# V projected three turns ahead, a new order in the first and the last turn, and the output bias added tile by tile

**Profile.** How to read it: one execution, slowest core, us unless ns; L and a number is a source line. 1 busy time by engine, 2 the same in 40 slices (tenths; PEclk the granted TensorE clock), 3 DMA queues, 4 the chain that set the end, 5 groups by cost and what they waited for, 6 DMA issues and landing times.

```text
span 212.4 us, 4545 instructions
## 1 busy us (share of the span) xinstructions
PE 180.8 (85%) x1754; PEld 132.9 (63%) x1754; DVE 138.6 (65%) x325; ACT 80.8 (38%) x174; POOL 78.3 (37%) x96
## 2 busy tenths in 40 slices
PE   0899879288994999999999999898687859689993
PEld 0567535155782788788788787676375655448751
DVE  6124897982876588588588588649759612566463
ACT  2213323211671268268258258551273513112100
POOL 7302998560056002982601601600602550004640
PEclk9999969976997999999999999999999969999999
DMA  5946376672000844672664670569310526610201
GB/s 181 249 109 158 91 157 178 141 196 56 0 3 1 205 97 147 145 210 86 133 168 142 144 216 27 134 193 303 101 40 1 173 71 163 189 37 9 82 27 40
DMA packets 26477, 25.51 MB, mean 120 GB/s; under 512 B 9613, under 2 KB 24857, under 8 KB 26456
## 3 DMA queue, kind: packets, MB, share of 16 engines
q1 hardware_dynamic: 24754, 22.60, 40.7%
q0 software_dynamic: 864, 2.07, 3.2%
q10 hardware_dynamic: 838, 0.55, 0.8%
HBM read 8.36 MB, written 5.06 MB: 63 GB/s over the span
## 4 chain that ended last, share of the span: by engine, by line
PE 74%; DVE 16%; DMA 3%; issue 2%; ACT 2%; POOL 0%; SPq 0%; DVEq 0%; POOLq 0%
PE pj L436 12%; PE pv L514 10%; PE sT L499 9%; PE sc L471 9%; PE pj L457 9%; DVE nmax L955 5%; PE sc L695 4%; PE misc L528 4%; DMA ctx_sb<-in_ctxT 3%; PE pj L679 3%; PE pj L445 3%; DVE xn L918 2%; PE sc L457 2%; PE sT L695 2%; DVE mparts L962 1%
## 5 line engine op out<-in xcount | busy, mean ns | idle before, releaser
L955 DVE TENSOR_REDUCE nmax<-sc 112x1 f32<-112x375 f32 x128 | 67.1, 542 | 28.3 <-PE sc L471 25.7
L793 ACT ACTIVATE prob<-sT 125x448 f32<-125x448 f32 x96 | 49.9, 544 | 60.0 <-PE sT L499 59.6
L471 PE MATMUL sc<-k,q 126*112 126x375 bf16 x128 | 41.5, 342 | 9.8 <-DVE nmax L955 9.1
L499 PEld LDWEIGHTS sT<-q,k 128*125 128x125 bf16 x384 | 32.1, 139 | 8.0 <-issue 3.1
L1226 POOL TENSOR_SCALAR ve<-mv 112x1 f32<-112x1 f32 (+2 forms) x11 | 2.7, 249 | 91.2 <-DVE mv L1024 78.4
L499 PE MATMUL sT<-q,k 128*125 128x112 bf16 x384 | 35.0, 225 | 0.9 <-ACT prob L793 0.7
L436 PE MATMUL pj<-ctx_sb,wk_sb 128*128 128x375 f32 x64 | 29.3, 592 | 6.8 <-DMA ctx_sb<-in_ctxT 6.8
L471 PEld LDWEIGHTS sc<-k,q 126*112 126x112 bf16 x128 | 16.4, 132 | 18.9 <-DVE nmax L955 15.2
L457 PE MATMUL pj<-wv_sb,ctx_sb 128*125 128x256 f32 x84 | 23.2, 408 | 0.0
L514 PE MATMUL pv<-prob,v_sb 125*32 125x112 f32 x768 | 22.7, 269 | 0.0
L436 PEld LDWEIGHTS pj<-ctx_sb,wk_sb 128*128 128x128 f32 x64 | 14.3, 233 | 13.2 <-issue 8.4
(11 more groups left out here) (148 smaller groups left out, 243.2 us busy)
## 6 DMA issues: line engine op xcount, KB each, us to landing
k<-parts_k SPq DMA_DIRECT2D x42, 187.5 KB, 2.9
q<-parts_q SPq DMA_DIRECT2D x45, 56.0 KB, 2.4
ctx_sb<-in_ctxT SPq DMA_DIRECT2D x8, 281.2 KB, 3.8
wT_sb<-in_wT SPq DMA_DIRECT2D x8, 256.0 KB, 3.1
slots<-xin SPq DMA_DIRECT2D x1, 1799.0 KB, 8.2
k<-parts_k SPq DMA_DIRECT2D x12, 93.8 KB, 2.3
xin<-slots SPq DMA_DIRECT2D x8, 112.9 KB, 2.2
xin<-slots SPq DMA_DIRECT2D x8, 112.0 KB, 2.2
```

What stands on the lines that cost most here:

```text
L471: pe.matmul(sc[i % 2][0:NQ, 0:NK], q6[0:MAXROW, b % RING, h, :], k6[0:MAXROW, b % RING, h, :], start=True, stop=True).then_inc(s_sc, 1)
L499: mm = pe.matmul(st[n % 2][0:CK, j * NQ:(j + 1) * NQ], k6[:, b % RING, h, c * CK:(c + 1) * CK], q6[:, b % RING, h, :], start=True, stop=True)
L793: nc.scalar.activation(prob[0:CK, n, :], st[n % 2][0:CK, 0:4 * NQ], ACT.Exp, scale=SCALE).then_inc(s_p, 1)
L955: nc.vector.tensor_reduce(nmax[:, h:h + 1], sc[i % 2][0:NQ, 0:NK], axis=AX.X, op=ALU.max, negate=True).then_inc(s_max, 1)
```

**Starting point.**

| | before |
|---|---|
| time, median of 3 runs | 215.04 us (213.04 to 216.35) |
| profiled execution: span | 212.4 us |
| TensorE (PE) busy, 0 to 212.4 us | 180.8 us, 85% |
| VectorE (DVE) busy | 138.6 us, 65% |
| ScalarE (ACT) busy | 80.8 us, 38% |
| GpSimd (POOL) busy | 78.3 us, 37% |
| share of the chain that ended last | PE 74%, DVE 16%, DMA 3% |

**Reference program.**

```python
# x (8, 112, 256), ctx_768 (8, 375, 192); 16 heads of 16; all float32
q = (layernorm(x) @ Wq + bq), k = ctx @ Wk + bk, v = ctx @ Wv + bv    # split into 16 heads
attn = softmax(einsum('bhqd,bhkd->bhqk', q, k) * 16 ** -0.5)
o = einsum('bhqk,bhkd->bhqd', attn, v).reshape(8, 112, 256) @ Wo + bo
x = x + tanh(g_xattn) * o
t = layernorm(x).reshape(896, 256)
probs = softmax(t @ wg)                       # 8 experts
idx = argmax(probs)
mask = one_hot(idx, 8)
loc = cumsum(mask, axis=0) - mask             # place in the expert's list
mask = mask * (loc < 112)                     # 112 places for each expert
gate = sum(probs * mask)
y = gate * (t @ W[idx].T + b[idx])            # tokens past the 112 places get zero
out = x + tanh(g_ffn) * y
```

**Modification.** V of tile t + 3 instead of t + 1 is projected in turn t; V of tiles 1 to 3 is projected in the first turn, through the banks `st[0]` and `pv`. The rings for V and for the context have five and four buffers instead of three, and the loads of context tiles 2 and 3 are issued with the first loads. The first turn is written out. Rows 3 to 7 of the first normalisation and the product `tbo` move from VectorE to GpSimd, and GpSimd adds the output bias tile by tile. The split of the maxima uses another operation. The last turn is written out for each engine, with the routing of tiles 0 to 5 behind its last maximum and the work of tile 7 among the products of the experts.

```diff
+CTX_RING = 4
+V_RING = 5
+VW = HD + 1
+AHEAD = 3
...
         def v_psum01(b):
-            return (sc[0][0:CK, :] if b == 0 else pj[0:CK, 0, :]).rearrange(
+            return (st[0][0:CK, :] if b <= AHEAD else pj[0:CK, 0, :]).rearrange(
                 "p (c h d) -> p c h d", c=2, h=H)
 
         def v_psum2(b):
-            return (sc[1][0:CK, 0:D] if b == 0 else pj[0:CK, 1, 0:D]).rearrange("p (h d) -> p h d", h=H)
-
-
-        XN_TURNS = (((0, 1), st[0]), ((1, 3), misc), ((3, 5), st[0]), ((5, 7), st[1]), ((7, 8), misc))
+            return (pv[0:CK, 0:D] if b <= AHEAD else pj[0:CK, 1, 0:D]).rearrange(
+                "p (h d) -> p h d", h=H)
+
+
+        XN_TURNS = (((0, 1), st[0]), ((1, 3), misc), ((3, 5), misc), ((5, 7), misc), ((7, 8), misc))
...
+            sp.dma_start(wk_sb[:, :, 128:D], wk_v[:, :, 128:D]).then_inc(s_wk2, 16)
+            sp.dma_start(x_sb[:, 1:3, :], x_rows[:, 1:3, :]).then_inc(s_x12, 16)
+            sp.dma_start(wv_sb[:, :, :], wv.rearrange("c p n -> p c n")).then_inc(s_wv, 16)
+            load_ctx(1)
+            sp.dma_start(x_sb[:, 3:B, :], x_rows[:, 3:B, :]).then_inc(s_xrest, 16)
+            load_ctx(2)
+            load_ctx(3)
...
             def project_v(b, n):
+                if n == 0:
+                    pe.wait_ge(s_ctx[b % CTX_RING], 16 * (b // CTX_RING + 1))
+                    if b >= 1:
+
+                        pe.wait_ge(s_ve, 2 * b)
+                    if b > AHEAD:
+                        pe.wait_ge(s_rest, min(2 * b + 1, 2 * B + 1))
                 at = v_psum01(b)[:, n, :, :] if n < 2 else v_psum2(b)
...
             for n in range(NCH):
                 project_v(0, n)
-            pe.wait_ge(s_cones, 2)
+            turn_xn(1)
             project_k(1, 0)
             project_k(1, 1)
-            pe.wait_ge(s_ve, 2)
-
-            for t in range(B):
+            first_scores(0, 2)
+            pe.wait_ge(s_xnTe, 2)
+            project_q(1, 0)
+            project_q(1, 1)
+            first_scores(2, 3)
+            project_v(1, 0)
+            first_scores(3, 4)
+            project_v(1, 1)
+            first_scores(4, 5)
+            project_v(1, 2)
+            first_scores(5, 6)
+            pe.wait_ge(s_cones, 2)
+            project_k(2, 0)
+            first_scores(6, 7)
+            project_k(2, 1)
+            first_scores(7, 8)
+            project_q(2, 0)
+            project_q(2, 1)
+            first_scores(8, 9)
+            project_v(2, 0)
+            first_scores(9, 10)
+            project_v(2, 1)
+            first_scores(10, 11)
+            project_v(2, 2)
+            first_scores(11, 12)
+            turn_xn(2)
+            project_v(3, 0)
+            first_scores(12, 13)
+            turn_xn(3)
+            project_v(3, 1)
+            first_scores(13, 14)
+            project_v(3, 2)
+            first_scores(14, 16)
+            pe.wait_ge(s_xnTe, 4)
+            turn_max(0)
+
+            for t in range(1, LAST):
...
+                    if t + AHEAD < B:
                         for c in range(NCH):
-                            if n == at(V_AT, t)[c]:
-                                project_v(t + 1, c)
+                            if n == V_AT[c]:
+                                project_v(t + AHEAD, c)
...
+            last_scores(0, 2)
+            turned(LAST - 1, 0, 2)
+            last_scores(2, 3)
+            pe.wait_ge(s_x1, LAST - 1)
+            turn_xn2(LAST - 3)
+            turned(LAST - 1, 2, 4)
+            last_scores(3, 4)
+            turned(LAST - 1, 4, 5)
+            last_scores(4, 5)
+            turned(LAST - 1, 5, 6)
+            last_scores(5, 6)
+            logits(LAST - 3)
+            turn_xn2(LAST - 2)
+            turned(LAST - 1, 6, 7)
+            last_scores(6, 7)
+            turned(LAST - 1, 7, 8)
+            last_scores(7, 8)
+            logits(LAST - 2)
+            turned(LAST - 1, 8, 9)
+            half_of_probs_v(LAST - 1, 0)
+            turned(LAST - 1, 9, 10)
+            last_scores(8, 9)
+            turn_last_max(0)
+            turned(LAST - 1, 10, 11)
+            last_scores(9, 10)
+            turned(LAST - 1, 11, 12)
+            last_scores(10, 12)
+            half_of_probs_v(LAST - 1, 1)
+            last_scores(12, 13)
+            turned(LAST, 0, 1)
+            last_scores(13, 14)
+            turned(LAST, 1, 3)
+            last_scores(14, 15)
+            turned(LAST, 3, 4)
+            last_scores(15, 16)
+            turned(LAST, 4, 5)
+            through_wo(LAST - 1)
+            turn_last_max(1)
+            turned(LAST, 5, 6)
 
             def turn_expert(e):
...
+            half_of_probs_v(LAST, 0)
+            turn_xn2(LAST - 1)
+            turned(LAST, HALF, HALF + 2)
+            logits(LAST - 1)
+            pe.wait_ge(s_tri, 2)
+            places(0)
+            turned(LAST, HALF + 2, HALF + 4)
             pe.wait_ge(s_wT, 16 * E)
             pe.wait_ge(s_pick, 1)
-            turn_xn2(LAST - 1)
-            scores_T(LAST, HALF)
-            half_of_probs_v(LAST, 0)
-            logits(LAST - 1)
-            scores_T(LAST, HALF + 1)
             dense(0, 0)
-            scores_T(LAST, HALF + 2)
-            scores_T(LAST, HALF + 3)
+            turned(LAST, HALF + 4, UNITS)
             dense(0, 1)
             places(1)
-            scores_T(LAST, HALF + 4)
-            scores_T(LAST, HALF + 5)
+            half_of_probs_v(LAST, 1)
             dense(0, 2)
-            half_of_probs_v(LAST, 1)
+            pe.wait_ge(s_mix, 1)
+            through_wo(LAST)
             dense(0, 3)
+            turn_xn2(LAST)
             turn_expert(0)
+            logits(LAST)
+            dense(1, 0)
             turn_expert(1)
             product(0)
...
+                if b >= V_RING:
+                    act.wait_ge(s_pv, 2 * (b - V_RING) + 2)
...
+            leave_v01(1)
+            leave_v2(1)
+            act.wait_ge(s_mid, queries_of(1))
+            lay_queries(1, 1)
+            act.wait_ge(s_lo, queries_of(1) - 3)
+            lay_queries(1, 2)
+            leave_hi_k(2)
+            leave_hi_q(2)
+            leave_v01(2)
+            leave_v2(2)
+            leave_mid_k(2)
+            leave_mid_q(2)
+            leave_xnT(2)
+            leave_xnT(3)
+            leave_v01(3)
+            leave_v2(3)
...
-                nc.vector.tensor_copy(mparts[:, 0, :], nmax[:, :]).then_inc(s_mhi, 1)
+                nc.vector.scalar_tensor_tensor(mparts[:, 0, :], nmax[:, :], 1.0, nmax[:, :],
+                                               ALU.mult, ALU.max).then_inc(s_mhi, 1)
...
             dve.wait_ge(s_xrest, 16)
+            take_max(0, 0)
+            take_max(0, 1)
+            rest_of_k(1)
+            rest_of_q(1)
+            take_max(0, 2)
+            take_max(0, 3)
             statistics(3, B)
-
-            for t in range(B):
...
-                        normalise(2, 3, B)
...
-                    if t == 0 and n == 7:
-                        dve.wait_ge(s_tanh, 1)
-                        dve.wait_ge(s_bo, 16)
-                        nc.vector.tensor_scalar(tbo[:, :], bo_sb[:, :], tanh_sb[:, 0:1], None, ALU.mult)\
-                            .then_inc(s_tbo, 1)
...
-                        if n == TOP_AT:
-                            dve.wait_ge(s_eno, 1)
-                            dve.wait_ge(s_token, 1)
-                            top_expert(0)
-                        if n == GATES_AT:
-                            gates(0)
-                            assign(0)
+            last_maxima(0, 8)
+            split_last_max(0)
+            last_maxima(8, 14)
+            normalise_heads(LAST - 1)
+            last_maxima(14, 16)
+            split_last_max(1)
+            add_x(LAST - 1)
+            sums_2(LAST - 1)
+            variance_2(LAST - 1)
+            dve.wait_ge(s_eno, 1)
+            dve.wait_ge(s_token, 1)
+            top_expert(0)
             normalise_2(LAST - 1)
+            gates(0)
+            assign(0)
             top_expert(1)
             gates(1)
             weigh(1)
-            for e in range(6):
-                combine(0, e)
+            combine(0, 0)
+            combine(0, 1)
             normalise_heads(LAST)
-            combine(0, 6)
-            combine(0, 7)
-            result(0)
+            combine(0, 2)
+            combine(0, 3)
             add_x(LAST)
             sums_2(LAST)
             variance_2(LAST)
+            combine(0, 4)
+            combine(0, 5)
+            normalise_2(LAST)
+            combine(0, 6)
+            combine(0, 7)
+            top_expert(2)
+            result(0)
+            gates(2)
...
+            first_rstd(2, 3, B)
+            link(nc.gpsimd.tensor_scalar(minus_mean[:, 3:B], mv1[:, 3:B, 0], -1.0, None, ALU.mult))
+            pool.wait_ge(s_rstd, 3)
+            for b in range(3, B):
+                nc.gpsimd.tensor_scalar(xn[:, b, :], x_sb[:, b, :], minus_mean[:, b:b + 1],
```

(132 more changed lines are left out.)

264 lines of the change are left out of this document (107 added, 157 removed).

**Predicted.** The prediction took TensorE to bound the kernel, its path broken at the start and the end. Its terms, -6.4 - 3.9 + 1.5 - 3.5 = -12.3 us, led to 203 us, range 197 to 209.

**Effect.** Run time went down by 7.0%.

The changed kernel takes 199.48 us (median of 4 runs, 198.03 to 200.48); the kernel before took 214.04 us beside it (4 runs, 212.92 to 216.35). The ratio is 0.9296, interval 0.9215 to 0.9377: faster by about 15 us.

What follows compares the result with a forecast made beforehand.

Steps and rivals of the forecast that it cites:

- waits at the start: First two turns: TensorE's waits for the first split (2.7 us), second split (2.3) and context tile 3 (1.4) go, together 6.4 us.
- V moved ahead: Turns 5 and 6 carry no V, gaining 2.6 and 1.3 us; V of tiles 2 and 3 charges the first turn 1.5.
- reordered end: At the end, other work fills TensorE's waits for tile 6's normalised rows and sums of expert products: 3.5 of 4.5 us gained.
- The charge of 1.5 us in the first turn: First turn: V of tiles 2 and 3 adds 5.2 us, partly filling TensorE's idle time; 1.5 us charged.
- The other side: Strongest rival: V costs its whole 5.2 us in the first turn, later routing makes experts' loads hold TensorE; about 218 us.

**Why the prediction was right, and where its sum was not.**

The prediction was 203 us, between 197 and 209; the kernel takes 199.5 us. It summed removed waits at the start (-6.4 us), V moved ahead (-3.9 and +1.5) and a reordered end (-3.5).

**Main cause.** Two things made the gain. One is that VectorE no longer stands behind GpSimd in the first two turns, nor does work that GpSimd can do: with the old copy, the long addition, the long fill and the normalising and bias product on VectorE put back into the changed kernel it took 207.9 us (ratio to the kernel before 0.963 instead of 0.930, about 7 us of the 15), and TensorE waited 6.6 us for two copies of 112 x 16 values. In the trace 5.4 us of the 7.8 us lost in these two turns are the stands themselves. The other is the rewritten end: with it alone the kernel before took 206.8 us (ratio 0.961, interval 0.951 to 0.970; 5.1 us behind the last split in the traces). How the gain divides between the two is not settled: in the changed kernel's own trace 12.3 of the 14.9 us are there by the fifth turn and only 2.9 us come behind the last split, where the granted clock fell once. Of V three turns ahead, the change's most visible part, no gain is shown.

**The waits at the start.** That GpSimd's addition and fills had to do with the waits for the splits of the maxima was foreseen, but the waits were put in the wrong places. The prediction has TensorE standing 2.7 us for the split of the first turn; that wait lies in the second turn, and for the first turn's split TensorE did not wait, as it was still at work on V. The 2.3 us that it gave to the second split are a wait for a maximum in the first turn, before either split. All three waits of its 6.4 us are gone in the changed kernel, and so are the other waits for maxima in the first turn, 5.7 us in all with the 2.3; a new one of 1.4 us stands before the first turn's split. That putting the old instructions back costs about the same, 5.8 to 7.1 us by the ratios, is in part luck. In the old order, exchanging the split's operation alone gave 2.8 us and shortening GpSimd's instructions alone 3.6 us; in the trace of the latter all of it came in the second turn and the freed split of the first gained nothing, since TensorE itself came late. Only in the new order, which has TensorE at the split in time, does the first turn pay as well (21.7 us with the old instructions put back, 18.1 without).

**V three turns ahead.** This is the step that failed. The prediction credited 3.9 us for the V that turns 5 and 6 no longer have, 2.6 and 1.3 us. With V back at one turn ahead the changed kernel took 199.2 us instead of 199.5, and by the ratios 1.3 us more, inside the intervals: no gain is shown. Without V, turn 5 is 0.6 us shorter, but TensorE then idles a little, its granted clock is 0.90 in turn 6, 48 products take 2.44 us instead of 1.34, and turn 6 is 1.0 us longer. Where turn 5 kept its V and only turn 6 had none, with V two turns ahead, the clock of turn 6 stayed at 1.00. The charge of 1.5 us in the first turn was near (1.1 us there, 0.25 us by the end of the second).

**The end.** The forecast of 3.5 us was taken from TensorE's waits. In the changed kernel's own trace 2.9 us are gained behind the last split. With the new end alone it is 5.1 us, of which 2.2 us are idle time and the rest TensorE's work: 1.7 us more of it fit into the last turn, and the granted clock did not fall behind it.

**The other side.** The fear that V in the first turn would cost its whole 5.2 us and that later routing would hold up the experts did not come about: V cost 1.1 us, and the end shows no wait for the experts' rows.

That the total came out within 3.5 us has to do with errors that cancel. By the two traces the first five turns gained 12.3 us, where the sum has 4.9 (6.4 less 1.5); from there to the last split 0.3 us were lost, where it has 3.9 gained; the end gained 2.9, where it has 3.5. The first turns, sized 7.4 us too small, stand against a credit for V that did not come. How much of the rest of these first turns, 12.3 us less the 7.8 put back, belongs to the earlier context load, to the early split of the query bias and to the interleaving was not separated.

**What to carry to other kernels.**

Look at each VectorE instruction's longest time beside its median: one that usually took 0.17 us and once 3.5 us ended with a GpSimd instruction here, and either that one is cut up or the VectorE instruction gets a form that doesn't conflict. Freeing one engine pays only as far as the next one arrives in time, so the order and the freeing have to be tried together. Work taken out of TensorE's turn need not shorten the next ones: here TensorE idled for some tenths of a microsecond, its granted clock fell to 0.90 in the turn behind, and that turn became 1.0 us longer.

**What was not expected of the hardware.**

A two-input VectorE operation of 112 x 16 values stood for 3.28 us beside a GpSimd addition although both inputs were the same tile, and took 0.17 us beside a GpSimd fill of 3.52 us. And with the 2.6 us of matmuls for V taken out of turns 5 and 6, turn 6 took 1.0 us longer, at a granted clock of 0.90 instead of 1.00.
